# Attention heads of two query tiles interleaved one by one in a four-layer kernel

### What is the reference?

```python
x = x + _L0_ffn_ref(_L0_cond_ref(x, fside_16xSxS_0, mask_BxS_bk0, ...), ...)
...
# in both attentions, for batch b, head h, query i, keys j <= i:
#   s[j]  = q[b,h,i] . k[b,j] + bias[h,i,j]      (masked keys left out)
#   s0    = q[b,h,i] . null_k + null_bias[h]
#   out   = (sum_j exp(s[j]-m) v[b,j] + exp(s0-m) null_v) / (sum_j exp(s[j]-m) + exp(s0-m))
```

### What was edited?

Within a batch the slots alternate: long head 0, short head 0, long head 1, and so on. Long scores keep two double banks of PSUM, short scores get one bank. The short tile's transposes come three slots after its scores, the long tile's five. The values of both tiles of a batch, and the transposes back, are made in one place. The null term, totals, reciprocals and outputs work on both tiles' eight heads at once. The query parts are staged for a whole batch, in one buffer for each batch. The short tile's probabilities move into a buffer that is free in this phase.

```diff
-                self.g, self.b, self.s, self.h = g, w // 8, w // 4 % 2, w % 4
+                self.g, self.b, self.h, self.s = g, w // 8, w // 2 % 4, w % 2
...
-                pe.wait_ge(dve_s.sem, dve_s.after("neg", x.n - 2))
+                pe.wait_ge(dve_s[s].sem, dve_s[s].after("neg", x.n - (1 if s else 2)))
...
-            def transposes(x):
-                pe.wait_ge(act_s.sem, act_s.after("exp", x.n))
-                pe.wait_ge(act_t.sem, act_t.after("first", x.n - 1))
...
+            def turn_short(x):
+                if x.s:
+                    pe.wait_ge(act_s[1].sem, act_s[1].after("exp", x.n))
+
+                    pe.wait_ge(act_t[0].sem, act_t[0].after("out", x.n - 1))
+                    turn(x, 0, 0, x.qt + 1).then_inc(pe_t[1].sem, 1)
+
+            def turn_long(x):
+                if not x.s:
+                    pe.wait_ge(act_s[0].sem, act_s[0].after("exp", x.n))
+                    pe.wait_ge(dve_t.sem, dve_t.after("out", x.n - 1))
+                    turn(x, 1, 4, x.qt + 1).then_inc(pe_u.sem, 1)
+
+                    pe.wait_ge(act_t[1].sem, act_t[1].after("out", x.n))
+                    turn(x, 0, 0, 4).then_inc(pe_t[0].sem, 1)
...
+            def all_values(x):
+                if x.begins:
+
+                    pe.wait_ge(dve_o.sem, dve_o.after("ot", x.pair - 1))
+                    pe.wait_ge(act_t[1].sem, act_t[1].after("out", x.n + 3))
+                    values(x, 1, 0, x.tiles[1] + 1)
+                    pe.wait_ge(act_t[0].sem, act_t[0].after("out", x.n + 3))
+                    pe.wait_ge(dve_t.sem, dve_t.after("out", x.n + 3))
+                    values(x, 0, 0, x.tiles[0] + 1).then_inc(pe_v.sem, 1)
...
-            units(pe, (0, scores), (9, first_values), (11, second_values), (12, turned_back), (4, transposes))
+            units(pe, (0, scores), (12, all_values), (3, turn_short), (5, turn_long), (14, turned_back))
...
-            units(dve, (13, outputs), (0, negated), (1, null_differences), (4, second_blocks), (3, totals))
+            units(dve, (15, outputs), (0, negated), (5, second_blocks), (7, null_differences), (10, totals))
...
-            units(act, (11, outputs), (4, first_blocks), (0, exponentials), (2, null_probability))
+            units(act, (13, outputs), (3, short_blocks), (5, long_blocks), (0, exponentials), (8, null_probability))
```

More of the change, by code:

```diff
@@ L526, in core_phase @@
     with Phase(nc, pool) as ph:
-        stage = ph.sb("stage", [P, 2, 2, 2, P], F32R)
+        stage = ph.sb("stage", [P, B, 2, 2, 2, P], F32R)
         bias = (ph.sb("bias_l", [P, 4, LONG * P]), ph.sb("bias_s", [P, 4, SHORT * P]))
[L529 to L541, removed]
+        spare = [c["cur"][:, i * NT // 2:(i + 1) * NT // 2, :].rearrange("p (k c) d -> p k (c d)", c=2) for i in range(2)]
+        prob = (ph.sb("prob_l", [P, 4, LONG * P]), spare[0])
@@ new lines, in core_phase @@
+        pT = (ph.sb("pT_l", [P, LONG, 4 * P]), spare[1])
+        oT = ph.sb("oT", [P, 4 * P])
+        nsn = ph.sb("nsn", [P, B, 2, 4])
+        nmax = ph.sb("nmax", [P, B, 2, 4])
+        rsum = ph.sb("rsum", [P, B, 2, 4])
+        diff = ph.sb("diff", [P, B, 2, 4])
+        p0 = ph.sb("p0", [P, B, 2, 4])
+        nvp = ph.sb("nvp", [P, B, 8, DH])
+        tot = ph.sb("tot", [P, 8])
+        rinv = ph.sb("rinv", [P, B, 2, 4])
+        ot = ph.sb("ot", [P, 8, DH])
+        ps_l = ph.ps("ps_l", [P, 2, 2 * BANK])
@@ L542, in core_phase @@
+        ps_h = ph.ps("ps_h", [P, BANK])
         ps_pt = ph.ps("ps_pt", [P, 2, BANK])
-        ps_o = ph.ps("ps_o", [P, 2, BANK])
+        ps_o = ph.ps("ps_o", [P, BANK])
         bias_in = [[ph.sem() for _ in range(4)] for _ in range(2)]
         sp_b = ph.sem()
[L547 to L552, removed]
@@ L553, in core_phase @@
-        act_t = ph.steps("first", 8)
-        dve_t = ph.steps("second", 8)
+        gp_s = [ph.steps("null hi0 waited0 lo0 hi1 waited1 lo1") for _ in range(2)]
+        pe_s = [ph.steps("scores", 8) for _ in range(2)]
+        dve_s = [ph.steps("waited neg", 8) for _ in range(2)]
+        act_s = [ph.steps("exp", 8) for _ in range(2)]
+        pe_t = [ph.steps("turned", 8) for _ in range(2)]
+        pe_u = ph.steps("turned", 8)
+        act_t = [ph.steps("out", 8) for _ in range(2)]
+        dve_t = ph.steps("out", 8)
@@ L560, in core_phase @@
         dve_f = ph.steps("tot rinv nvp")
-        dve_o = ph.steps("ot o")
+        dve_o = ph.steps("ot long short")
         block = ph.stack.enter_context(nc.Block())
@@ L567, in __init__ @@
             def __init__(self, p, g, w):
-                self.g, self.b, self.s, self.h = g, w // 8, w // 4 % 2, w % 4
-                self.qt = p if self.s else TB - 1 - p
+                self.g, self.b, self.h, self.s = g, w // 8, w // 2 % 4, w % 2
+                self.tiles = (TB - 1 - p, p)
+                self.qt = self.tiles[self.s]
                 self.W = (self.qt + 1) * P
[L571 to L575, removed]
+                self.group = p * G + g
+                self.pair = self.group * 2 + self.b
+                self.n = self.pair * 4 + self.h
+                self.begins = w % 8 == 0
         def units(eng, *stages):
@@ L604, in halves @@
         def halves(x):
-            return [(0, x.W)] if x.W <= BANK else [(0, x.W // 2), (x.W // 2, x.W)]
+            return [(0, x.W // 2), (x.W // 2, x.W)] if x.s == 0 else [(0, x.W)]
         def scored(x):
[L610 to L613, removed]
+            if x.s:
+                return ps_h[:, 0:x.W]
+            return ps_l[:, x.h % 2, :].rearrange("p (a n) -> p a n", a=2)[:, :, 0:x.W // 2]
         def spans(x, buf):
             v = buf[x.s][:, x.h, 0:x.W]
-            return v if x.W <= BANK else v.rearrange("p (a n) -> p a n", a=2)
+            return v if x.s else v.rearrange("p (a n) -> p a n", a=2)
         def place(h):
@@ L627, in _ @@
                 with sp.Fori(0, G) as g:
[L628 to L634, removed]
+                    for w in range(8):
+                        x = Slot(p, g, w)
+                        sp.wait_ge(dve_s[x.s].sem, dve_s[x.s].after("neg", x.n - 4))
+                        sp.sem_inc(sp_b, 1)
+                        sp.dma_start(bias[x.s][:, x.h, 0:x.W], bias_src(g * 4 + x.h, x.qt)).then_inc(bias_in[x.s][x.h], 16)
@@ L636, in _ @@
         @block.gpsimd
         def _(gp):
-            gp_s.open(gp)
+            for s in gp_s:
+                s.open(gp)
             def queries(x):
-                if x.h:
+                if not x.begins:
                     return
[L643 to L657, removed]
@@ new lines, in queries @@
+                for s in range(2):
+                    quad, tile = x.pair, x.b * TB + x.tiles[s]
+                    gp.wait_ge(dve_d.sem, dve_d.after("diff", quad - 2))
+                    gp.tensor_copy(nsn[:, x.b, s], att["nsn"][:, tile, bass.ds(x.g * 4, 4)]).then_inc(gp_s[s].sem, 1)
+                    gp.wait_ge(pe_s[s].sem, pe_s[s].after("scores", quad * 4 + 3 - 8))
+                    for hp in range(2):
+                        own, other = slice(hp * DH, (hp + 1) * DH), slice((1 - hp) * DH, (2 - hp) * DH)
+                        q_t = att["qo"][own, tile, bass.ds(x.g * 2, 2), :]
+                        gp.tensor_copy(stage[own, x.b, s, hp], q_t).then_inc(gp_s[s].sem, 1)
+                        gp.wait_ge(gp_s[s].sem, gp_s[s].after(f"hi{hp}", quad))
+                        gp.sem_inc(gp_s[s].sem, 1)
+                        gp.tensor_tensor(stage[other, x.b, s, hp], q_t, stage[own, x.b, s, hp].bitcast(F32),
+                                         ALU.subtract).then_inc(gp_s[s].sem, 1)
+                        gp.wait_ge(gp_s[s].sem, gp_s[s].after(f"lo{hp}", quad))
@@ L662, in _ @@
         def _(pe):
-            for s in (pe_s, pe_t, pe_u, pe_v, pe_o):
+            for s in (*pe_s, *pe_t, pe_u, pe_v, pe_o):
                 s.open(pe)
             def scores(x):
-                u, W, b = x.h % 2, x.W, x.b
+                s, W, b = x.s, x.W, x.b
                 if x.h == 0:
-                    pe.wait_ge(gp_s.sem, gp_s.after("lo1", x.quad))
-                pe.wait_ge(dve_s.sem, dve_s.after("neg", x.n - 2))
+                    pe.wait_ge(gp_s[s].sem, gp_s[s].after("lo1", x.pair))
+                pe.wait_ge(dve_s[s].sem, dve_s[s].after("neg", x.n - (1 if s else 2)))
@@ L671, in scores @@
                 for j, (lo, hi) in enumerate(halves(x)):
-                    at = j * BANK
+                    out = ps_h[:, 0:W] if s else ps_l[:, x.h % 2, j * BANK:j * BANK + hi - lo]
                     diagonal = P if hi == W else 0
                     if hi - lo > diagonal:
-                        pe.matmul(ps_s[:, u, at:at + hi - lo - diagonal], c["ident16"][:], att["km"][:, b, lo:hi - diagonal],
+                        pe.matmul(out[:, 0:hi - lo - diagonal], c["ident16"][:], att["km"][:, b, lo:hi - diagonal],
@@ L683, in scores @@
-                ins.then_inc(pe_s.sem, 1)
-            def transposes(x):
```

(125 more changed lines are left out.)

26 lines of the change are left out of this document (1 added, 25 removed).

### What does the profiler show before the change?

How to read it: one execution, slowest core, us unless ns; L and a number is a source line. 1 busy time by engine, 2 the same in 40 slices (tenths; PEclk the granted TensorE clock), 3 DMA queues, 4 the chain that set the end, 5 groups by cost and what they waited for, 6 DMA issues and landing times. The chain is left out here.

```text
span 3360.9 us, 58486 instructions
## 1 busy us (share of the span) xinstructions
PE 2560.8 (76%) x16126; PEld 1993.4 (59%) x16127; DVE 1605.7 (48%) x4400; ACT 1402.2 (42%) x3300; POOL 778.5 (23%) x1016
## 2 busy tenths in 40 slices
PE   5799999983884552694469999998689998173595
PEld 2467777773774451463246677777577777162585
DVE  3477766642113134122576776664488883225011
ACT  2366667741221231231245666674344442043121
POOL 0022333212012134003123322322242320304101
PEclk9999999995987776897789999999899999695798
DMA  3021222101860756312002222220200000192785
GB/s 104 28 85 57 85 67 76 56 15 36 320 159 31 219 156 235 104 55 71 27 0 86 80 62 85 63 79 14 72 1 1 0 0 10 58 289 66 261 317 174
DMA packets 144195, 311.44 MB, mean 93 GB/s; under 512 B 21814, under 2 KB 95671, under 8 KB 137761
## 3 DMA queue, kind: packets, MB, share of 16 engines
q1 hardware_dynamic: 131744, 277.71, 25.0%
q0 software_dynamic: 12288, 31.83, 3.4%
HBM read 266.71 MB, written 52.90 MB: 95 GB/s over the span
## 5 line engine op out<-in xcount | busy, mean ns | idle before, releaser
L748 DVE CUSTOM_DVE_ANT_0 prob_l<-ps_s,bias_l,nsn 128x1024 f32<-128x1024 f32 (+3 forms) x256 | 277.1, 1082 | 184.1 <-DVEq L747 182.2
L681 PE MATMUL ps_s<-khi,stage 128*128 128x512 f32 (+5 forms) x768 | 342.1, 445 | 0.0
L948 POOL DMA_INDIRECT yg<-slot_outputs,slot x128 | 129.2, 1009 | 848.8 <-PEq L87 451.7
L812 ACT ACTIVATE prob_l<-prob_l,nmax 128x1024 f32<-128x1024 f32 (+3 forms) x256 | 252.3, 986 | 66.1 <-DVE nmax L748 62.9
L681 PE MATMUL ps_s<-klo,stage 128*128 128x512 f32 (+5 forms) x768 | 264.7, 345 | 0.0
L675 PE MATMUL ps_s<-km,ident 128*128 128x384 bf16 (+5 forms) x704 | 217.3, 309 | 10.5 <-POOL stage L655 10.0
L714 PE MATMUL ps_o<-pT_l,v 128*64 128x256 f32 x1664 | 207.8, 387 | 0.0
L646 POOL COPY nsn<-nsn 128x4 f32 (+1 forms) x128 | 24.1, 188 | 785.0 <-DVE diff L765 651.0
L655 POOL TENSOR_TENSOR stage<-qo,stage 64x256 fp32r<-64x256 f32 x256 | 188.1, 735 | 47.3 <-POOLq L654 47.3
L1490 ACT ACTIVATE hT<-ps_h,ws 128x128 f32<-128x128 f32 x312 | 89.0, 368 | 263.3 <-PE ps_h L1463 263.3
L804 ACT ACTIVATE pT_l<-ps_pt 128x512 f32<-128x512 f32 x256 | 152.7, 596 | 100.8 <-PE ps_pt L689 97.6
(11 more groups left out here) (323 smaller groups left out, 6021.9 us busy)
## 6 DMA issues: line engine op xcount, KB each, us to landing
ws<-in_L_ffn_experts_dram SPq DMA_DIRECT2D x39, 2052.0 KB, 7.5
ws<-in_L_cond_experts_dram SPq DMA_DIRECT2D x78, 384.0 KB, 4.4
xs<-slot_rows SPq DMA_DIRECT2D x156, 128.0 KB, 3.5
slot_outputs<-ys SPq DMA_DIRECT2D x156, 128.0 KB, 3.8
bias_l<-in_fside_16xSxS_dram SPq DMA_DIRECT2D x16, 512.0 KB, 3.6
mlp_w<-in_L_ffn_experts_dram SPq DMA_DIRECT2D x8, 1024.0 KB, 14.3
bias_by_partition<-bias_table SPq DMA_DIRECT2D x1, 8192.0 KB, 33.9
bias_l<-bias_by_partition SPq DMA_DIRECT2D x16, 512.0 KB, 3.7
```

Source lines behind the costliest of these rows:

```text
L681: ins = pe.matmul(ps_s[:, u, at:at + hi - lo], stage[:, x.s, x.h % 2, x.h // 2, :], att[part][:, b * S + lo:b * S + hi], start=False, stop ...
L748: dve.tensor_tensor_reduce(out=spans(x, prob), in0=scored(x), in1=spans(x, bias), scale=-1.0, scalar=nsn[:, s, h:h + 1], op0=ALU.add, op1= ...
L812: act.activation(prob[x.s][:, x.h, 0:x.W], prob[x.s][:, x.h, 0:x.W], ACT.Exp, bias=nmax[:, x.s, x.h:x.h + 1], scale=-1.0, accum_out=rsum[: ...
L948: gp.indirect_dma_start(out=yg[:, k, t, :], out_offset=None, in_=self.ys_dram[0:self.n_slots, :], in_offset=bass.IndirectOffsetOnAxis(ap=s ...
```

### What were the times without the change?

| what | before |
|---|---|
| median of three runs | 3358.08 us (3356.73 to 3358.83) |
| profiled execution, its span | 3362.85 us, 3360.9 us |
| whole span: TensorE, VectorE, ScalarE, GpSimd busy | 2560.8, 1605.7, 1402.2, 778.5 us |
| 300 to 430 us (in the first core): the same four busy | 129.34, 91.28, 86.43, 39.46 of 130 us |
| granted TensorE clock from 300 to 430 us | 1.00 |

### Faster or slower?

The edit cost 1.2% of the run time.

The kernel became 1.1% slower: 3394.84 us (median of 6 runs, 3391.63 to 3402.65) beside 3358.08 us, 37 us more by the medians. The ratio of the runs is 1.0115 with a 95% interval of 1.0100 to 1.0131, which is about 38 us.

The account below looks back on a forecast made before the run. The prediction took TensorE to set the pace in both attention cores, busy throughout the stretch shown. From 3358 us it took 40 us of gain and added 20 us of waits and 5 us of drain: 3343 us, range 3300 to 3385.

Parts of the forecast that it names:

- fewer and longer runs on TensorE: Attention cores: one run of 36 value products and transposes back in one place save 0.63 us a batch, 40 us in all.
- the ends of the two attention cores: End of both attention cores: the later drain costs 5 us for the two.
- The way to the other side: Attention cores: concentrated waits cost TensorE 1 us a batch, 64 us against 40 saved, about 3387 us; slower given 0.34.
- 0.3 us of waits for a batch: Attention cores: loss from TensorE's waits and VectorE's eight-head output step ahead of a score, 20 us in all.
- 3.1 us for the chain of bias step, exponential and copy: Before a short head's transposes: 1.14 + 1.03 + 0.59 = 2.76 us, about 3.1 with accumulator reads and hand-overs, at 896 columns.
- 2.98 us for TensorE's work on two heads: Old batch without its values: (16.45 - 4.54) / 4 = 2.98 us of TensorE time for two heads.
- Less for the two other pairs: Chain ahead of short heads' transposes: about 3.1 us for 896 columns, more for 1024, less for the two others.
- Three of four long heads had no cover: Each batch: with all values in one run, three of four pairs of heads have nothing to hide the chain.
- 0.42 us from the values' single run: Each batch: one run of 36 value products instead of three saves 0.42 us, at 0.21 us for each run.
- 0.21 us from the transposes back: Each batch: transposes back made in one place and not two should save about one more 0.21 us.

### Why was the prediction wrong?

The prediction was 3343 us, a gain of 15 us, with a range of 3300 to 3385 us; measured were 3394.84 us, 37 us more than before. It added up 40 us gained by fewer and longer runs on TensorE, 20 us lost to waits for a PSUM bank and 5 us lost at the ends of the two attention cores. These mechanisms were there, on either side; the sum failed in the sizes. The way to the other side that the prediction named, 1 us of waits a batch and 3387 us, came near.

**The main cause.** A short head's transposes go into the PSUM bank that holds the first four blocks of the long head turned just before. ScalarE empties it behind the exponential of the next long head, and that exponential waits for VectorE's bias step. TensorE has too little other work to hide this. Its idle time ahead of the short heads' 640 transposes grew from 2.2 to 64.9 us in the whole program. With these transposes in the other bank, beside the long head's last blocks that VectorE takes out, the ratio to the kernel before fell from 1.0115 to 1.0021 (1.0009 to 1.0032), about 31 of the 38 us, and the waits for ScalarE's copy of long blocks from 61.8 to 2.6 us; 47.3 us of waits for VectorE's copy took their place. That kernel also turns a long head's first blocks before its last ones; with this order alone, and the bank as it was, the ratio rose to 1.0195. With one more ScalarE copy, shown with 0.40 us, between the exponential and the copy that empties the bank, the waits grew from 61.8 to 99.0 us, and the ratio to 1.0203.

**The step that failed: 0.3 us of waits for a batch.** The prediction took this, 20 us in all, for TensorE's waits for the bank. In the pair of 896 and 256 keys the three long heads that have no values behind them waited 0.30, 0.02 and 1.13 us (1.55, 1.27 and 2.38 us from the scores' start to the transposes, beside the 1.25 us without a wait): 1.45 us, five times as much. Over the four pairs it was 1.1 to 1.45 us. Both sides of the comparison were off. I took 3.1 us for the chain of bias step, exponential and copy, and at the worst place it took 3.81 us, since VectorE did the output step of eight heads and the work behind it before it came to the long head's bias step. And I took 2.98 us for TensorE's work on two heads, an average of the old batch without its values; in the new kernel, at this place, the work was done in 320.55 - 317.83 = 2.72 us. About 0.13 us of the old average were the transposes back, which now stand elsewhere. What made TensorE's work denser also took away cover.

**"Less for the two other pairs" held for the chain and the waits, not for the loss.** The waits were 1.30 and 1.1 us a batch with 768 and 640 keys, less than the 1.45 us with 896. But these two pairs of tiles lost 4.8 and 6.7 us in a core, that of 896 keys 4.6 us, and only that of 1024 keys gained, 1.1 us. With 640 keys much of the gain went: the long heads' own transposes took 2.87 us a batch instead of 2.40, since their first blocks go into the same bank and waited for ScalarE's copy of the short head's four blocks. In the kernel with the short heads in the other bank they took 2.46 us.

**Three of four long heads had no cover, as forecast, but the run's length is not the cause.** The prediction said that with all values in one run three of four pairs of heads have nothing to hide the chain. The waits came at those three (0.30, 0.02 and 1.13 us), and not at the fourth (1.34 us from its scores' start to the values, 1.36 in the kernel before). With 18 of 36 value products a batch left out, the time fell by 124 us for 126 us of work, and TensorE waited 61.7 us for the same copy as with the whole run (61.8 us). ScalarE does stand idle for 4.36 us in the run, for its next instruction waits for the first transposes behind it, but a run of half the length changed nothing in the waits. Whether values spread over the batch again would hide the chain was not tried.

**The gain was there, and with 896 and 256 keys larger than forecast.** Per batch of this pair I forecast 0.42 us from the values' single run and 0.21 us from the transposes back. The values took 4.04 us instead of 4.33, the four transposes back 0.44 us in one place instead of 0.54 us in two: 0.29 and 0.10 us. What I had not counted is that the four short heads' scores, up to what follows them, took 1.67 us a batch where they took 2.13, and the long heads' transposes 3.15 instead of 3.21: 0.46 and 0.06 us more. In sum 0.91 us, and not 0.63.

**The ends of the cores were put at half their size.** From the core's last score product to its last output it took 16.7 us instead of 12.3, in each of two cores: 9 us, where I took 5 us for both.

Together, by medians of the first core: waits of 1.32 us on average (1.43, 1.45, 1.30 and 1.1 for the four pairs) in 64 batches are 85 us, the gain 0.91 us x 64 = 58 us (measured in one pair alone), the ends 9 us; 85 - 58 + 9 = 36 us, near the 38 measured. As the gain is from one pair, and smaller with 640 keys, this checks no more than the order of size. The 85 us are more than the 64.9 us of idle time, because a wait counts from the start of an operation that without it begins 0.16 us before the modelled end of the one ahead.

**VectorE's output step** is a part of the chain but not a cause by itself. One slot later it shortened the worst wait from 2.38 to 2.03 us and yet made the kernel slower (ratio 1.0139), because the short heads behind it came late; together with the other bank it turned a ratio of 1.0021 into 1.0121. Wherever it was tried it stood ahead of something that TensorE needed soon. No place without that was tried. Nor was another order on ScalarE: at the worst place the blocks were turned at 319.31 us, and ScalarE stood idle until the exponential at 319.78 us, but its program has the copy behind that, at 320.92 us.

The Trainium skill says in Perfetto Trace Analysis, section Matmuls, that independent matmul groups should rotate through different PSUM banks, so that one bank is emptied while the next group runs. This case agrees in part: with the short heads' transposes in another bank than the long heads' first blocks 61.8 us of waits became 2.6 us, but the other bank was shared as well, with the long heads' last blocks, and 47.3 us of waits for VectorE's copy came in their place.

In every second one of the last batches of the pair of 896 and 256 keys the longest of the three waits is 0.4 us longer (2.38 and 2.79 us in turn). The trace shows what stands there: VectorE's loop covers two batches, its branch back runs at 351.79 and 385.80 us, and the bias steps behind it, at the head of this chain, start 0.65 us after VectorE's last work; in the batches between it is 0.23 to 0.24 us.

```profile
335.60 1.15 DVE L753 CUSTOM_DVE_ANT_0 prob_l<-ps_l,bias_l,nsn 128x896 f32<-128x896 f32 x1 [0.24 <-DVEq L752]
...
352.79 1.15 DVE L753 CUSTOM_DVE_ANT_0 prob_l<-ps_l,bias_l,nsn 128x896 f32<-128x896 f32 x1 [0.65 <-DVEq L752]
```

No run without that branch was made. What stays open: of the 7 us that the kernel with the other bank is above the one before, the ends of the cores explain 3 us (14.4 and 13.2 us, instead of 12.3 in both).

### What carries over to other kernels?

Before two kinds of work share a PSUM bank in turn, write down the whole chain that empties it: what stands ahead of the emptying copy in that engine's program order, and what that waits for. Compare this chain with the work that the matrix engine has left in the new order, not in the old one, and do it at the worst place of the loop, where the rare large steps stand, and not for the average step. When an interleaving packs the matrix engine more densely, the cover for such chains gets thinner by the same amount.

### What did the runs show of the hardware that was not expected?

A run of matrix products costs little more than its products: 36 in one run took 4.04 us and 16 + 12 + 8 in three runs 4.33 us, so each start of a run was worth about 0.15 us here and not the 0.21 us that the runs' busy times gave, which overlap what comes next. And ScalarE started a copy 0.30 us after the start of another that the profile shows with 0.40 us: in a chain, an added step cost less than its own length.
